# Scanning the second half tile by tile, and pacing each tile's experts by itself

**Profile.** One profiled execution on the slowest core, in us unless ns is written; L12 is line 12 of the kernel. 1 busy time (PEld: TensorE's weight loads), 2 busy tenths in 40 slices (PEclk: granted clock), 3 DMA queues, 4 the chain that ended last, 5 costly groups with the idle time before them and its releaser, 6 DMA issues.

```text
span 229.1 us, 3259 instructions; the slowest of 8 cores (222.0 to 229.1 us)
## 1 busy us (share of the span) xinstructions
PE 205.3 (90%) x1032; PEld 127.8 (56%) x1035; DVE 168.9 (74%) x321; ACT 103.1 (45%) x263; POOL 99.9 (44%) x94
## 2 busy tenths in 40 slices
PE   5846998678899999879999999999999989999991
PEld 1423422122444336435667667666578669999991
DVE  5589899999998993697854985486994897635313
ACT  2386776994399524043131222132311335666660
POOL 7129028767475662407432562474353464220000
PEclk9997755555555555755559955597956999999998
DMA  5021391200002920000000000000000000000000
GB/s 99 0 32 17 73 260 48 34 1 0 0 16 61 252 66 14 9 3 0 0 0 0 0 0 3 0 3 3 0 13 0 3 0 0 11 5 1 14 0 11
DMA packets 9465, 6.02 MB, mean 26 GB/s; under 512 B 2264, under 2 KB 8424, under 8 KB 9448
## 3 DMA queue, kind: packets, MB, share of 16 engines
q1 hardware_dynamic: 9448, 5.82, 10.8%
HBM read 4.96 MB, written 0.46 MB: 24 GB/s over the span
## 4 chain that ended last, share of the span: by engine, by line
PE 61%; issue 8%; DVE 4%; ACT 0%; POOLq 0%; POOL 0%; DVEq 0%; ACTq 0%
PE drive L784 16%; PE h_bank L864 12%; PE y_bank L877 10%; PE c_rows L803 9%; PE misc L826 5%; PE drive L779 2%; PE drive L877 2%; DVE state L1062 1%; PE drive L864 1%; PE c_rows L864 1%; PE misc L844 1%; PE h_bank L750 1%; PE misc L836 1%; DVE attn_shift L1100 1%; DVE term L1078 0%
## 5 line engine op out<-in xcount | busy, mean ns | idle before, releaser
L530 POOL TENSOR_TENSOR y_acc<-y_acc,term 128x512 f32<-128x512 f32 x56 | 71.2, 1273 | 53.8 <-DVE term L1078 53.6
L1062 DVE TENSOR_TENSOR_SCAN state<-decay,drive 128x512 f32<-128x512 f32 x64 | 77.8, 1217 | 20.7 <-PE drive L784 16.5
L784 PE MATMUL drive<-b_spread,u_rows 128*128 128x128 bf16 x256 | 66.6, 393 | 6.7 <-DVE state L1062 4.4
L651 ACT ACTIVATE hidden<-h_bank,late 128x128 f32<-128x128 f32 x96 | 31.5, 365 | 67.1 <-PE h_bank L864 66.4
L617 ACT ACTIVATE decay<-delta,a_neg 128x252 f32<-128x252 f32 (+1 forms) x88 | 45.5, 592 | 10.7 <-DVE state L1062 9.2
L784 PEld LDWEIGHTS drive<-b_spread,u_rows 128*128 128x128 bf16 x256 | 29.7, 123 | 31.6 <-DVE state L1062 12.4
L864 PE MATMUL h_bank<-z2T,w_up 128*128 128x128 f32 x192 | 38.0, 329 | 0.0
L1078 DVE TENSOR_TENSOR term<-state,c_rows 128x512 f32<-128x512 f32 x56 | 37.3, 665 | 0.0
L803 PE MATMUL c_rows<-c_sb,chunk_rows 12*128 12x512 bf16 (+1 forms) x64 | 34.8, 544 | 0.4 <-DVE term L1078 0.4
L864 PEld LDWEIGHTS h_bank<-z2T,w_up 128*128 128x128 f32 x192 | 30.5, 226 | 6.7 <-issue 6.1
L877 PE MATMUL y_bank<-w_down,hidden 128*128 128x128 f32 x192 | 31.4, 318 | 0.4 <-ACT hidden L651 0.4
(11 more groups left out here) (155 smaller groups left out, 178.1 us busy)
## 6 DMA issues: line engine op xcount, KB each, us to landing
w_up<-in_W SPq DMA_DIRECT2D x1, 2048.0 KB
w_down<-in_W SPq DMA_DIRECT2D x8, 256.0 KB
b_spread<-b_rep SPq DMA_DIRECT2D x48, 8.0 KB
x_in<-in_x SPq DMA_DIRECT2D x2, 128.0 KB, 3.2
out<-z_tok SPq DMA_DIRECT2D x4, 64.0 KB, 1.6
c_parts_dram<-cb_part SPq DMA_DIRECT2D x2, 96.0 KB, 2.3
c_sb<-c_parts_dram SPq DMA_DIRECT2D x6, 32.0 KB
late<-in_late SPq DMA_DIRECT2D x1, 160.5 KB, 3.6
```

Source lines behind the costliest of these rows:

```text
L530: nc.gpsimd.tensor_tensor(sums, sums, term[:, a % TERM_RING, :, :], ALU.add).then_inc(term_added, 1)
L651: nc.scalar.activation(hidden[:, unit % HIDDEN_RING, :], up_bank(unit)[:, 0:P], ACT.Gelu, bias=b_up[:, e, k:k + 1]).then_inc(hidden_ready, 1)
L784: last = nc.tensor.matmul(to[:, n, :, :], u_rows[:, h * HBLOCKS + q, :], b_spread[k][:, :, q, first:first + GROUP].rearrange("p t n -> p n ...
L1062: nc.vector.tensor_tensor_scan(state[:, i % STATE_RING, :], decay[:, decay_slot(h, g), w, :, :].rearrange("p n t -> p (n t)"), drive[i % 2 ...
```

**Old kernel.**

| what | value |
|---|---|
| time, median of 3 (lowest to highest) | 229.16 us (229.02 to 231.69) |
| the profiled execution: its time, its span on the slowest core | 230.83 us, 229.1 us |
| spans of the 8 cores | 229.1, 226.3, 222.1, 222.0, 223.4, 224.4, 226.9, 222.7 us |
| mean granted TensorE clock of the 8 cores | 0.720, 0.731, 0.777, 0.757, 0.750, 0.751, 0.731, 0.770 |
| busy on the slowest core: TensorE, VectorE, ScalarE, GpSimd | 90%, 74%, 45%, 44% |

**Computes.**

```python
# attention part, per chunk of 64 tokens, x normalised before
delta = softplus(dt_proj(delta_lo) + dt_proj_b)
def step(h, inp):
    dt, bt, ct, xt = inp
    h = exp(dt[..., None] * A) * h + dt[..., None] * bt[:, None, :] * xt[..., None]
    return h, einsum('mdn,mn->md', h, ct)
attn = einsum('bld,od->blo', y + x * D, out_proj_w)
x = x + layernorm(attn)
# expert part, on z = layernorm(x)
gate = softmax(z @ w_gate.T)            # top 2 of 8 keep their weight, the others get 0
h = gelu(einsum('td,edh->teh', z, W1) + b1)
out = einsum('ted,te->td', einsum('teh,ehd->ted', h, W2) + b2, cw)
x = x + layernorm(out)
```

**Patch.** The second half's scan order changes: before, groups 0 to 3 go over all four chunks, then groups 4 to 7 tile by tile; after, all 8 groups are scanned for tile 2 and then all 8 for tile 3. Tile 2's last scan step moves from 55 to 47. The expert slots were one sequence over all tiles, 2 a step from step 36; now each tile has its own start (38, 49, 60, 78), 3 slots a step up to step 64 and 2 a step after. Only the last tile uses the spare PSUM banks (before, tiles 2 and 3). The extra matmuls before a drive were one in each of steps 24 to 35; now one in steps 29 to 32 and three in steps 33 to 38. The tables of steps for attention, norms and gate move with the scan.

```diff
-TOGETHER = (7, 4)
+TOGETHER = (7, 0)
...
-SLOTS_ALL = TILES * UNITS + DOWN_LAG
-
-LATE_UNITS = HTILES * UNITS
-LAST_SLOTS = [(q + 1) * KT - 1 + DOWN_LAG for q in range(TILES * EXPERTS)]
+
+FREE_TILE = TILES - 1
+LATE_UNITS = FREE_TILE * UNITS
+LAST_SLOTS = [(e + 1) * KT - 1 + DOWN_LAG for e in range(EXPERTS)]
...
-WARM_FROM, WARM_UNTIL = 24, 36
+def fillers(i):
+
+    if i < FILL_FROM:
+        return 0
+    if i <= STEPS // 2:
+        return 1
+    return 3 if i <= SLOTS_FROM[0] else 0
...
-            return drive[0] if j >= HTILES and e % 2 else y_bank
+            return drive[0] if j >= FREE_TILE and e % 2 else y_bank
...
-                if WARM_FROM <= i < WARM_UNTIL:
+                for _ in range(fillers(i)):
...
-                    wait_for(pe, expert_added, j * EXPERTS + e - (1 if j > HTILES or j == HTILES and e > 0 else 0))
-                    if j == HTILES and e == 1:
+                    wait_for(pe, expert_added, j * EXPERTS + e - (1 if j == FREE_TILE and e > 0 else 0))
+                    if j == FREE_TILE and e == 1:
...
-                for s in slots_at(i):
-                    if s < TILES * UNITS:
-                        up(s)
-                for s in slots_at(i):
+                for j, s in slots_at(i):
+                    if s < UNITS:
+                        up(j * UNITS + s)
+                for j, s in slots_at(i):
                     if s in LAST_SLOTS:
                         for k in range(KT):
-                            down(LAST_SLOTS.index(s) * KT + k)
+                            down(j * UNITS + LAST_SLOTS.index(s) * KT + k)
...
-ATTEND_AT = (31, 41, 57, 67)
+ATTEND_AT = (31, 41, 51, 67)
...
-Z2_AT = (34, 46, 64, 77)
-GATE_AT = (35, 49, 65, 79)
+Z2_AT = (35, 46, 58, 77)
+GATE_AT = (36, 47, 59, 79)
...
-SLOTS_FROM = 36
...
-SLOTS_BESIDE, SLOTS_ALONE = 8, 2
+
+FILL_FROM = 29
+
+SLOTS_FROM = (38, 49, 60, 78)
+SLOTS_BESIDE, SLOTS_ALONE = 3, 2
+
+
+def first_slot(j, i):
+
+    since = SLOTS_FROM[j]
+    beside = max(min(i, STEPS) - since, 0) * SLOTS_BESIDE
+    alone = max(i - max(since, STEPS), 0) * SLOTS_ALONE
+    return min(beside + alone, UNITS + DOWN_LAG)
+
+
+def slots_at(i):
+
+    return [(j, s) for j in range(TILES) for s in range(first_slot(j, i), first_slot(j, i + 1))]
...
-def first_slot(i):
-
-    beside = (min(i, STEPS) - SLOTS_FROM) * SLOTS_BESIDE // 4
-    return min(max(beside + max(i - STEPS, 0) * SLOTS_ALONE, 0), SLOTS_ALL)
```

More of the change, by code:

```diff
@@ L708, in _ @@
                         start_acc(j)
-                for s in slots_at(i):
-                    if s < TILES * UNITS:
-                        gelu(s)
+                for j, s in slots_at(i):
+                    if s < UNITS:
+                        gelu(j * UNITS + s)
         @block.tensor
@@ L1236 @@
 CB_LO_AT, STEP_SIZES_AT, U_REST_AT, U_LO_AT = 6, 3, 9, 11
-ATTEND_AT = (31, 41, 57, 67)
+ATTEND_AT = (31, 41, 51, 67)
 ATTEND_FIRST = 1
[L1240 to L1244, removed]
-Z2_AT = (34, 46, 64, 77)
-GATE_AT = (35, 49, 65, 79)
[L1247 to L1251, removed]
+STATS_AT = (33, 43, 53, 70)
+POOL_ATTN_AT = (32, 42, 52, 68)
+MID_AT = (34, 44, 55, 72)
+POOL_MID_AT = (33, 43, 54, 71)
+ENTER_AT = (35, 45, 57, 74)
+Z2_AT = (35, 46, 58, 77)
+GATE_AT = (36, 47, 59, 79)
+LOGITS_AT = (38, 48, 60, 78)
+POOL_GATE_AT = (37, 47, 59, 79)
+WEIGHTS_AT = (40, 50, 62, 81)
+COMBINE_AT = (41, 51, 63, 82)
+BIAS_AT = (41, 51, 63, 83)
 FOLD_AT = 66
-SLOTS_FROM = 36
 FIRST_Z2_AFTER = 86
-SLOTS_BESIDE, SLOTS_ALONE = 8, 2
-ADD_LAG = 2
-def first_slot(i):
-    beside = (min(i, STEPS) - SLOTS_FROM) * SLOTS_BESIDE // 4
-    return min(max(beside + max(i - STEPS, 0) * SLOTS_ALONE, 0), SLOTS_ALL)
-def slots_at(i):
-    return range(first_slot(i), first_slot(i + 1))
+FILL_FROM = 29
[8 more added lines that the diff above has]
+    return [(j, s) for j in range(TILES) for s in range(first_slot(j, i), first_slot(j, i + 1))]
+ADD_LAG = 2
 def done_at(j):
@@ L1279, in add_at @@
 def add_at(j, e):
-    return next(i for i in range(4 * STEPS) if (j * EXPERTS + e + 1) * KT - 1 + DOWN_LAG in slots_at(i)) + ADD_LAG
+    return next(i for i in range(4 * STEPS) if (j, LAST_SLOTS[e]) in slots_at(i)) + ADD_LAG
 def finish_stats_at(j):
```

**After the run.** The kernel now needs 7.9% more time.

The changed kernel takes 248.5 us (248.1 to 252.9), against 230.2 us for the kernel before on the same chip: 1.079 times as long, 95% interval 1.069 to 1.089. The forecast was 221 us. Medians and ranges here are over all runs; ratios and intervals leave out, where enough runs are left, those in which the cores of one die had a lower clock and a longer time.

What follows compares the result with a forecast made beforehand. The prediction took TensorE to bound the kernel on the slowest core. Its sum, 229 - 13 (after scan) + 9 (moved units) + 6 (gelu wait) + 2 (fillers) - 12 (clock), gave 221 us, 213 to 233 in 8 of 10 cases.

Steps and rivals of the forecast that it cites:

- 9 of moved matmuls: In the scan: 20 expert units enter it, costing 9 us at the full clock and nearly twice that at half.
- both large terms: After the scan, 13 us less; inside the scan, 9 and 6 us more, less 12 us from the clock.
- TensorE bounds the scan: On the slowest core, TensorE bounds the kernel where the change acts: busy 10.00 of 10 us from 140 to 150 us.
- The third up waits some 0.3 us, up to 8 us in all: In scan steps, three ups meet two h_banks; the third waits 0.3 us, over 26 steps up to 8, counted as 6.
- 20 units fewer after the scan save 13 us: After the last scan: about 20 fewer units, 9 us by 0.45 each; about 31 us remain against 44, counted as -13.
- A denser stream brings back 12 us of clock: From step 33 on, a denser TensorE stream should hold the higher clock through more of the scan, saving 12 us.
- The strongest way to the other side: Through most of the scan the clock stays at half, 20 units cost 17 us, total about 236 us; slower had 0.20.
- The fillers cost 2 us: Ten more extra matmuls before the drives cost 2 to 4 us, counted as 2 in the sum.

**Why the prediction was wrong.**

The prediction took TensorE's time as the thing to be moved. It expected 13 us less after the scan, 3 us more inside it (9 of moved matmuls and 6 of a gelu wait, less 12 from a better clock) and 2 us of fillers: 221 us. It came out at 248.5. In the traces of the slowest cores the part after the last scan's start shrank by 0.7 us, the scan stretch grew by 17.6, and the part ahead by 0.6. So both large terms failed, by 12 and by 15 us.

**The main cause.** The change moved expert work into the scan at a pace at which two waits for PSUM banks hold TensorE up, and the part after the scan gave next to nothing back for it. They come with the third expert slot in a scan step. The third up matmul waits until a gelu has emptied one of two banks. And an expert's down matmuls wait until VectorE has read the one bank of the expert before, a read that stands behind the next scan in VectorE's program, which waits for the next drive, which TensorE issues after the downs: a ring of downs, drive, scan, read and the next downs. At the full clock a step such as scan 54, with downs, takes 3.64 us. Taking away both waits by reordering alone, the same matmuls at the same pace, brought it to 2.89 us, the stretch from scan 38 to scan 63 from 98.1 to 84.8 us, and the kernel from 248.5 to 233.9 us: 14.6 of the 18.3 us lost (248.5 less 230.2). By the ratios to the kernel before, each measured on its own occasion, it is less: 1.079 fell to 1.031, three fifths of the loss. Giving tile 2's units after the scan four banks instead of two, on top of that, brought 231.1 us, beside 229.8 for the kernel before.

**Waits, units and clock.** Between cores whose granted clock was nearly the same, 0.84 to 0.86, the stretch took 72.0 us before, 94.3 after and 84.2 with both waits gone. So some 10 us are the waits, and some 12 stay with the units moved in; what the slowest core gained beyond 10 us goes with its clock, 0.85 instead of 0.81. Even without the two waits the change is not faster: it had to win back those 12 us after the scan, and that part took 42.4 us, where it took 43.9 before.

**Neither wait shows its price alone.** They end within a few hundredths of a microsecond of each other in the trace. With the ups reordered alone the kernel took 249.1 us, with VectorE's read moved alone 252.5 us; only both together gave 14.6 us. The chain of waits names only the gelu. Reordering the ups also put one of them between the downs and the next drive, that is into this ring: such a step then took 3.86 us instead of 3.64. With the read moved alone it took 3.39 us, and that the kernel was slower even so goes with a lower granted clock over the scan (0.74 against 0.81), whose reason stays open.

**TensorE bounds the scan: right before, wrong after.** The step treated it as staying so. Before, with two slots a step, it was busy 79.6 of 80.5 us there, and the changed kernel with two slots a step takes 78.0 us for the stretch, at a clock of 0.70. After the change TensorE was busy 92.2 of 98.1 us and VectorE 63.7, and with downs in the step a ring between the two sets its length. Busy time is a weak witness here, as the ends of matmuls are modelled: at a clock of 0.84 TensorE counts as busy for 88.4 us with the waits, at 0.86 for 81.9 without, though it does as much work. The Trainium skill, page "Perfetto Trace Analysis", section "Identifying Performance Opportunities", says that the same gap recurring on the engine that should be full can mean too few buffers in PSUM for the next tile. By this, the trace agrees: TensorE waits for a gelu before its ups 17 times in the stretch, 4.0 us in all. Here the order of the ups took these gaps away; a further bank in the scan was not tried.

**"The third up waits some 0.3 us, up to 8 us in all": too small, and one wait of two.** The mechanism was seen, from a gelu that begins half a microsecond after its up, and was put at 6 us. In the step of scan 58 the third up starts 0.44 us after the second has ended (186.46 to 186.90 in the chain). The second hand-over, of the experts' accumulation bank, was not looked for. Together the two cost 0.75 us in a step with downs at the full clock, and about 10 us over the stretch at an equal clock.

**"20 units fewer after the scan save 13 us": failed.** By the prediction's own 0.45 us each, 20 units are 9 us; the other 4 rest on a shorter way of tile 3 to its experts, some 13 us from the last scan, for which it had no row. That way took 16.3 us before and 18.8 after (until tile 3's z2 is transposed): the tables leave it in the same step, 77, and the steps beyond 64 are still paced by two slots each. The remaining five experts of tile 2 no longer had the spare banks that the kernel before gave to tiles 2 and 3, so four units took 2.32 us instead of 1.79. That is worth 4 us: with four banks there and nothing else changed the kernel took 244.8 us. And the 20 units are missing behind z2, where they had covered tile 3's gate. The last 24.5 us hold more than the 32 units and the closing, which were put at 18.3. The rows of the changed kernel after z2, from the timeline:

```profile
222.76 0.71 PE L872 MATMUL h_bank<-z2T,w_up 128*128 128x128 f32 x4 [0.35 <-ACT z2T L651]
...
227.75 0.27 PE L848 MATMUL c_rows<-early,combine 128*8 128x128 f32 x1 [1.73 <-DVE combine L1146]
...
229.71 1.91 PE L885 MATMUL drive<-w_down,hidden 128*128 128x128 f32 x8
...
232.78 1.06 PE L885 MATMUL y_bank<-w_down,hidden 128*128 128x128 f32 x8
```

TensorE waits 1.73 us for the gate's weights, which tile 2's work used to cover, and the downs two microseconds later run at half the clock (1.91 us against 1.06).

**"A denser stream brings back 12 us of clock": half right, and outweighed.** The granted clock over the scan rose from 0.71 to 0.81 on the slowest cores, and to 0.85 with the waits gone. Between the cores of the kernel before, 0.85 instead of 0.71 went with 8.5 us less (72.0 against 80.5), so a rise of 0.10 is worth some 6 us by estimate, half of the 12. A ring in which 1.22 us of scan, 0.33 us of read and 0.87 us of drive stand the same at either clock gains less. The strongest way to the other side was named as a clock that stays at half; the kernel got slower with a better clock. The danger lay in dependences and in the tail, not in the clock.

**"The fillers cost 2 us": about right, but hidden.** Scan order and fillers alone, put into the kernel before, moved scan 38 from 105.0 to 107.0 us in the mean of the cores and left the stretches behind it as they were. In the changed kernel scan 38 begins at 105.2 us instead of 104.6 on the slowest cores. There the expert units start two steps later, at step 38 instead of 36, and so come after the point where the stretch begins; that this is what hides the fillers was not tested by itself.

**What to carry to other kernels.**

Before putting more work into a step of a software pipeline, list for each buffer that it reuses who empties it, and where that read stands in the emptier's own program: raising the pace from two to three slots turned a read with a step to spare into one that the downs of the next step wait for. When one wait is taken away and nothing changes, look in the timeline for a second one that ends at the same moment, and ask whether the edit put its piece into that one's ring; take both away before dropping the theory. Compare stretches between cores with the same granted clock, or the clock's share passes for that of the edit. When work leaves a tail, check what else it did there, and whether anything in the tail starts earlier: here it covered another tile's gate and had banks of its own, and the next tile's steps stayed where they were.

**What the runs showed of the hardware.**

The four matmuls of a drive take the same time at both clocks. In the kernel before, chain of waits, core 0 (the first pair at a granted clock of 0.50, the second at 1.00; c_rows takes 0.54 and 0.32 us):

```profile
103.65 0.85 PE drive L784 x4
104.50 0.54 PE c_rows L803
...
152.08 0.87 PE drive L784 x4
152.95 0.32 PE c_rows L803
```

Eight records of downs, by contrast, take 1.71 and 0.89 us. So a large fixed part of a scan step gains nothing from the clock; what holds the drive at 0.87 us was not looked into.
